# Routed experts: from dense units over every row to blocks of chosen rows behind the last pass

**Trace summary.** How to read it: one execution, slowest core, us unless ns; L and a number is a source line. 1 busy time by engine, 2 the same in 40 slices (tenths; PEclk the granted TensorE clock), 3 DMA queues, 4 the chain that set the end, 5 groups by cost and what they waited for, 6 DMA issues and landing times. The chain is left out here.

```text
span 3282.6 us, 47070 instructions
## 1 busy us (share of the span) xinstructions
PE 3133.6 (95%) x17568; PEld 1709.1 (52%) x17568; DVE 2269.5 (69%) x4227; ACT 1817.0 (55%) x2635; POOL 648.7 (20%) x1206
## 2 busy tenths in 40 slices
PE   6999989999999999999999999999999999999999
PEld 4545433278645453337864544334786454433487
DVE  6855688666685578856678457885667845798455
ACT  3565656753456665674355566566434656656632
POOL 0221010024122201012412120101341311110033
PEclk9999999999999999999999999999999999999999
DMA  3322022023131202111312120220232212021023
GB/s 138 50 34 46 1 33 37 11 66 113 32 58 30 41 1 39 30 35 61 111 35 45 24 40 1 41 38 26 75 97 43 40 23 38 12 38 30 11 86 98
DMA packets 124680, 148.57 MB, mean 45 GB/s; under 512 B 31576, under 2 KB 82112, under 8 KB 124172
## 3 DMA queue, kind: packets, MB, share of 16 engines
q1 hardware_dynamic: 124452, 145.56, 20.4%
HBM read 75.04 MB, written 4.46 MB: 24 GB/s over the span
## 5 line engine op out<-in xcount | busy, mean ns | idle before, releaser
L807 DVE TENSOR_REDUCE small<-psum 128x1 f32<-128x512 f32 (+6 forms) x1856 | 1127.8, 656 | 208.6 <-PE psum L657 188.5
L767 ACT ACTIVATE work<-psum 128x1024 f32<-128x1024 f32 (+5 forms) x1024 | 917.0, 935 | 409.5 <-PE psum L687 308.4
L657 PE MATMUL psum<-work 96*128 96x512 bf16 (+4 forms) x2688 | 645.2, 309 | 32.2 <-DVE small L807 17.2
L1984 PE MATMUL psum<-rounded_work 128*128 128x512 f32 x2592 | 594.8, 391 | 3.4 <-issue 3.4
L687 PE MATMUL psum<-work 99*128 99x512 bf16 (+4 forms) x2048 | 562.6, 358 | 16.2 <-ACT work L767 12.4
L1984 PEld LDWEIGHTS psum<-rounded_work 128*128 128x128 f32 x2592 | 486.0, 188 | 106.0 <-issue 5.2
L721 PE MATMUL psum<-work 128*32 128x512 f32 (+4 forms) x4480 | 508.4, 525 | 1.6 <-ACT work L767 1.4
L657 PEld LDWEIGHTS psum<-work 96*128 96x128 bf16 x2688 | 236.2, 97 | 522.7 <-DVE small L807 327.9
L687 PEld LDWEIGHTS psum<-work 99*128 99x128 bf16 (+1 forms) x2048 | 177.5, 97 | 199.0 <-ACT work L767 67.8
L2085 ACT CAST rounded_work<-work 128x512 fp32r<-128x512 f32 x144 | 89.4, 621 | 341.5 <-DVE work L2126 319.7
L823 DVE RECIPROCAL small<-psum 128x16 f32<-128x16 f32 x96 | 24.8, 258 | 271.5 <-PE psum L730 271.5
(11 more groups left out here) (292 smaller groups left out, 3777.2 us busy)
## 6 DMA issues: line engine op xcount, KB each, us to landing
work<-work SPq DMA_DIRECT2D x640, 96.0 KB, 3.0
work<-combine SPq DMA_DIRECT2D x64, 512.0 KB, 4.0
work<-in_w_gate SPq DMA_DIRECT2D x64, 128.0 KB, 3.5
work<-in_w_up SPq DMA_DIRECT2D x64, 128.0 KB, 3.4
work<-in_w_down SPq DMA_DIRECT2D x64, 128.0 KB, 3.7
work<-in_x SPq DMA_DIRECT2D x8, 512.0 KB, 4.5
out<-x SPq DMA_DIRECT2D x8, 512.0 KB, 2.9
work<-work SPq DMA_DIRECT2D x128, 14.4 KB, 1.9
```

What stands on the lines that cost most here:

```text
L657: ins = nc.tensor.matmul(dst[:, c * n:(c + 1) * n], A.q_pair[0:ROWS, slot, h, P * i:P * (i + 1)], A.k_of(pair, h)[0:ROWS, s0:s0 + n], star ...
L767: nc.scalar.activation(probs[0:size, n % A.places, :, 0:P * many], banks(2 * (n % 2), 2)[0:size, :, 0:P * many], ACT.Exp, scale=DH ** -0.5 ...
L807: nc.vector.tensor_reduce(tops[:, pair % 2, places[0]:places[-1] + 1:step], src, AX.X, ALU.max) \
L1984: ins = nc.tensor.matmul(dst, a_parts[i], b_parts[j], start=start and n == 0, stop=stop and n == 2, skip_group_check=True)
```

**Timings so far.**

| | before |
|---|---|
| median of three runs | 3284.05 us |
| profiled execution's own time beside its span | span 3282.6 us; the three runs gave 3284.05, 3287.02 and 3282.78 us |
| TensorE (PE) busy | 3133.6 us, 95% |
| VectorE (DVE) busy | 2269.5 us, 69% |
| ScalarE (ACT) busy | 1817.0 us, 55% |
| GpSimd (POOL) busy | 648.7 us, 20% |
| moved by DMA | 148.57 MB, mean 45 GB/s |

**Task.**

```python
def _L1_ffn_ref(x, router_w, router_bias, up_proj, gate_proj, down_proj, sh_gate, sh_up, sh_down):
    flat = x.reshape(Bb * Tt, D)                        # x is layer-normed; 4096 rows of 256
    logits = flat @ router_w.T                          # 16 experts
    topk_scores, topk_idx = jax.lax.top_k(logits + router_bias, 2)
    topk_scores = jax.nn.softmax(topk_scores, axis=-1)
    combine = zeros((N, 16)).at[arange(N)[:, None], topk_idx].add(topk_scores)
    up_all = einsum('nd,kde->nke', flat, up_proj)       # 256 -> 128 for each expert
    gate_all = einsum('nd,kde->nke', flat, gate_proj)
    hidden = silu(gate_all) * up_all
    down_all = einsum('nke,ked->nkd', hidden, down_proj)
    out = einsum('nk,nkd->nd', combine, down_all)
    sh_hidden = silu(flat @ sh_gate.T) * (flat @ sh_up.T)
    return (out + sh_hidden @ sh_down.T).reshape(Bb, Tt, D)
...
x = x + _L1_ffn_ref(_layernorm(x), ...)
```

**Patch.** In each pass only the shared expert is computed with the rows (4 units). The normalised rows are stored to a table in HBM ("rows"), the result so far to another ("base"). For each sequence the router's choices are ranked by expert with bf16 matmuls, and each of the 2048 (row, choice) pairs gets a slot in a table sorted by expert ("sorted", 47 blocks of 256 slots). 16 indirect DMAs of GpSimd, each of 128 rows of 258 words, put the rows there through 3 buffers. For a pass other than the last, this is done at the start of the next pass, ahead of GpSimd's and SyncE's other work of that pass; for the last pass, behind its shared units. Behind the last pass, 47 blocks are computed in plain f32: a block is loaded, ScalarE reads its expert's number and copies that expert's weights (128 x 768) to a buffer, PE turns the rows (4 transposes) and makes gate and up (4 matmuls of 256 columns) and down (2), and GpSimd sends the 256 result rows with two indirect DMAs to "chosen". At the end all pairs (8 MB) are read back, weighted and added to the bases by VectorE, and the 4 MB output is stored. The bases of the first three passes are read back during the blocks.

```diff
+BLOCK = 256
+BLOCKS = NE + (2 * B * T) // BLOCK - 1
+WIDTH = D + 2
+ROW_BUFFERS, GATHERED, HELD = 3, 4, 3
...
         def expert_sync(b):
...
+            for half in range(2):
+                sp.wait_ge(*at("vector_norm", "normed", "wide", HT * half + HT - 1))
+                nc.sync.dma_start(rows_of("rows", b, HT * half, HT * (half + 1)), xn[:, HT * half:HT * (half + 1), :]).then_inc(*up("rows_stored", by=16))
...
         def expert_tensor():
...
-            for u in range(2 * LAST + 2):
+            for u in range(UNITS):
...
         def expert_vector():
...
+            if more():
+                unit(1)
+                dve.wait_ge(*at("x_loaded", "next"))
+                dve.wait_ge(*at("second_x_loaded", "next"))
+                for i in range(NT):
+                    norm_stats(i, x_next[:, i, :])
+                norm_variance("next", 0, NT)
+                best_two()
+                unit(2)
+                norm_root("next", 0, NT)
+                dve.wait_ge(*at("rows_stored"))
+                for i in range(NT):
+                    norm_rows("next", i, x_next)
+                unit(3)
+            else:
+                best_two()
+                for u in range(1, UNITS):
+                    unit(u)
+                slots_vector("last")
+            weights_of_best()
...
+        def rank_tensor(tag, place):
+            totals = bank(place)[:, 0:(NT + 1) * NE].rearrange("p (i e) -> p i e", e=NE)
+            pe.wait_ge(*(at_before("unit_vector", "chosen_marked") if tag == "before" else at("unit_vector", "chosen_marked")))
+            nc.tensor.matmul(bank(place)[:, 0:NT * NE], earlier_bf[:, :], member, start=True, stop=False, skip_group_check=True)
+            for i in range(NT):
+                many = NT - i
+                ins = nc.tensor.matmul(totals[:, i + 1:i + 1 + many, :], ones_bf, spread(member[:, NE * i:NE * (i + 1)], 1, many),
+                                       start=False, stop=(i == NT - 1), skip_group_check=True)
...
+        def slots_vector(tag):
...
...
+        def rows_sync(tag, b, buffers):
+            sp.wait_ge(*(at_before("rows_stored") if tag == "before" else at("rows_stored")))
+            for n in range(2 * NT):
+                k = n % ROW_BUFFERS
+                if n >= ROW_BUFFERS:
+                    sp.wait_ge(*at(ROW_SENT[k], tag, n - ROW_BUFFERS))
+                nc.sync.dma_start(buffers[k][:, 0:D], io["rows"][b, P * (n // 2):P * (n // 2 + 1), :]).then_inc(*up(ROW_READ[k], tag, n, by=16))
+
+        def rows_gpsimd(tag, b, buffers):
...
+            for n in range(2 * NT):
+                i, j, k = n // 2, n % 2, n % ROW_BUFFERS
+                marks = buffers[k].bitcast(U32)
+                if n >= ROW_BUFFERS:
+                    pool.wait_ge(*at(ROW_SENT[k], tag, n - ROW_BUFFERS))
+                nc.gpsimd.tensor_copy(marks[:, D:D + 1], choice_index[:, NT * j + i:NT * j + i + 1])
+                pool_own(nc.gpsimd.tensor_scalar(marks[:, D + 1:D + 2], twice, float(2 * (T * b + P * i) + j), None, ALU.add))
+                pool.wait_ge(*at(ROW_READ[k], tag, n))
+                nc.gpsimd.indirect_dma_start(out=io["sorted"], out_offset=bass.IndirectOffsetOnAxis(ap=slots[:, NT * j + i:NT * j + i + 1], axis=0),
+                                             in_=buffers[k], in_offset=None, bounds_check=BLOCKS * BLOCK - 1, oob_is_err=False) \
+                    .then_inc(*up(ROW_SENT[k], tag, n, by=16))
...
+        def last_tensor():
...
+            for s in range(BLOCKS + 2):
+                if s < BLOCKS:
+                    pe.wait_ge(*at(PAIR_LANDED[s % GATHERED], s))
...
+                    for k in range(KD):
+                        for j in range(2):
+                            ins = nc.tensor.transpose(bank(s % 2)[:, BLOCK * k + P * j:BLOCK * k + P * (j + 1)],
+                                                      gathered[s % GATHERED][:, WIDTH * j + P * k:WIDTH * j + P * (k + 1)], ident[:, :])
+                    ins.then_inc(*up("unit_tensor", "block_spun", s))
+                n = s - 1
+                if 0 <= n < BLOCKS:
+                    pe.wait_ge(*at("unit_scalar", "block_turned", n))
...
+                            ins = nc.tensor.matmul(bank(2 + n % 2)[:, BLOCK * part:BLOCK * (part + 1)],
+                                                   weights[:, D * part + P * k:D * part + P * (k + 1)], block_x[n % 2][:, k, :],
+                                                   start=(k == 0), stop=(k == KD - 1), skip_group_check=True)
+                    ins.then_inc(*up("unit_tensor", "block_projected", n))
+                n = s - 2
+                if 0 <= n < BLOCKS:
+                    pe.wait_ge(*at("unit_vector", "block_multiplied", n))
...
+                    ins.then_inc(*up("unit_tensor", "block_down", n))
+
+        def last_scalar():
+            act.wait_ge(*at("experts_landed"))
+            for s in range(BLOCKS + 1):
+                if s < BLOCKS:
+                    act.wait_ge(*at(PAIR_LANDED[s % GATHERED], s))
+                    number = nc.scalar.value_load(gathered[s % GATHERED].bitcast(U32)[0:1, D:D + 1], min_val=0, max_val=NE - 1)
+                    if s >= HELD:
+                        act.wait_ge(*at("unit_tensor", "block_down", s - HELD))
+                    nc.scalar.copy(fetched[s % HELD], experts[:, bass.ds(number * (3 * D), 3 * D)])
+                    act.wait_ge(*at("unit_tensor", "block_spun", s))
+                    if s >= 2:
+                        act.wait_ge(*at("unit_tensor", "block_projected", s - 2))
+                    nc.scalar.copy(block_x[s % 2].rearrange("p k t -> p (k t)"), bank(s % 2)).then_inc(*up("unit_scalar", "block_turned", s))
+                n = s - 1
+                if n >= 0:
+                    act.wait_ge(*at("unit_tensor", "block_projected", n))
...
+                    nc.scalar.activation(block_silu[n % 2], bank(2 + n % 2)[:, 0:BLOCK], ACT.Silu).then_inc(*up("unit_scalar", "block_silu", n))
+
+        def last_vector():
+            for s in range(BLOCKS + 2):
+                if s < BLOCKS:
+                    k = s % HELD
+                    pairs = gathered[s % GATHERED].bitcast(U32).rearrange("p (two c) -> p two c", two=2)
+                    dve.wait_ge(*at(PAIR_LANDED[s % GATHERED], s))
+                    if s >= HELD:
+                        dve.wait_ge(*at(OUT_SENT[k], s - HELD))
+                    nc.vector.tensor_copy(destinations[k], pairs[:, :, D + 1]).then_inc(*up("unit_vector", "destined", s))
+                n = s - 1
+                if 0 <= n < BLOCKS:
+                    dve.wait_ge(*at("unit_scalar", "block_silu", n))
...
+                    nc.vector.tensor_tensor(block_hidden[n % 2], block_silu[n % 2], bank(2 + n % 2)[:, BLOCK:2 * BLOCK], ALU.mult).then_inc(*up("unit_vector", "block_multiplied", n))
+                n = s - 2
+                if 0 <= n < BLOCKS:
+                    dve.wait_ge(*at("unit_tensor", "block_down", n))
+                    if n >= HELD:
+                        dve.wait_ge(*at(OUT_SENT[n % HELD], n - HELD))
+                    nc.vector.tensor_copy(block_out[n % HELD], bank(6 + n % 2)).then_inc(*up("unit_vector", "block_out", n))
...
+            for c in range(8):
...
+                dve.wait_ge(*at(CHUNK_LANDED[c], c))
+                for j in range(2):
+                    for i in range(CHUNK):
...
+                        ins = nc.vector.scalar_tensor_tensor(out=bases[b][:, tile, :], in0=chunk[:, i, j, :], scalar=combined[b][:, j, tile:tile + 1],
+                                                             in1=bases[b][:, tile, :], op0=ALU.mult, op1=ALU.add)
...
+        def last_gpsimd():
+            for n in range(BLOCKS):
+                pool.wait_ge(*at("unit_vector", "destined", n))
+                pool.wait_ge(*at("unit_vector", "block_out", n))
+                for j in range(2):
+                    ins = nc.gpsimd.indirect_dma_start(out=io["chosen"], out_offset=bass.IndirectOffsetOnAxis(ap=destinations[n % HELD][:, j:j + 1], axis=0),
+                                                       in_=block_out[n % HELD][:, D * j:D * (j + 1)], in_offset=None, bounds_check=2 * B * T - 1, oob_is_err=False)
+                    ins.then_inc(*up(OUT_SENT[n % HELD], n, by=16))
...
+        def last_sync():
...
+            for s in range(BLOCKS):
+                if s >= GATHERED:
+                    sp.wait_ge(*at("unit_scalar", "block_turned", s - GATHERED))
+                    sp.wait_ge(*at("unit_vector", "destined", s - GATHERED))
+                nc.sync.dma_start(gathered[s % GATHERED], pairs[s]).then_inc(*up(PAIR_LANDED[s % GATHERED], s, by=16))
...
+            for c in range(8):
+                nc.sync.dma_start(chunks[c].rearrange("p (i c) -> p i c", i=CHUNK), picks[:, CHUNK * c:CHUNK * (c + 1), :]).then_inc(*up(CHUNK_LANDED[c], c, by=16))
...
         def gpsimd_program(b):
...
             out_gpsimd(own_heads, resident["out0_b"][:, :], x_next)
+            if b:
```

(122 more changed lines are left out.)

286 lines of the change are left out of this document (161 added, 125 removed).

**Outcome.** New time over old: 1.0898, so slower.

The kernel after takes 3581.48 us (median of four runs, 3578.02 to 3584.78), the kernel before 3285.53 us in the four runs beside them: a ratio of 1.0898, 95% interval 1.0883 to 1.0914. It is slower by 296 us where 3185 us was forecast.

A forecast was written before the change was run, and what follows sets the result against it. PE was taken as the bound in the routed units. 3284 us less 518 for removed matmuls, plus 24, 24, 40, 281 (block loop) and 50 (tail) gave 3185 us, range 3090 to 3275 us.

The forecast's parts named there:

- Removed matmuls: Routed units of four passes, PE-bound: 32 of 36 units a pass go at 4.05 us each, 518 us, all on the path.
- 8 us of work that is bare now: Three passes lose the shade in which VectorE normalised the next rows: an estimated 8 us each, 24 us added.
- 8 us at each pass's start: 16 scatters at 2 to 2.5 us nearly fit GpSimd's 40.13 us idle time; 8 us per pass, 24 us added.
- 40 us for bare slots and scatters in the last pass: Last pass: slots and scatters have no other work to hide behind, 40 us added.
- The block loop: 47 expert blocks: one scatter pair in flight makes a step 5.8 us, 273 us, plus 8 us to fill.
- 50 us of tail: At the end 12 MB are moved, by overlapped transfers doing better than 180 GB/s: 50 us added.
- The strongest way to a slower kernel: Indirect issue takes 2.4 us: step 8.2 us, blocks 393 us, pass scatters 15 us more, about 3342 us; slower 0.11.

**Why the prediction was wrong.**

The forecast was 3185 us; the kernel took 3581.48 us. What failed is the list of what the change adds: a DMA of the set-up was left out, so that its cost stood at nothing. The change fills its sorted table with blanks by one DMA of 12.4 MB (the fill), issued by SyncE behind the constants. The forecast adds up what the expert stage, the pass starts and the end gain and lose, and has no term for a single instruction in the set-up. It is the main cause of the outcome: with only the order of its dimensions changed, rows outside and the 47 blocks inside, the kernel took 3185.45 us, 396 us less and 3% under the kernel before. In the trace of the kernel after, PE stands still for 395.1 us of the first pass in a single wait.

The mechanism has two parts, and runs show both. First, the fill used one DMA engine of 16: DMA share 0.06 and 27 GB/s with 47 as its slowest dimension, share 0.12 and 54 GB/s in packets of the same 44 KB when 46 of the blocks were one DMA (the kernel took 3349.04 us), share 1.01 and 270 GB/s with 128 rows outside. The Trainium skill, page "DMA: Bandwidth & Descriptors", section "Why a DMA increments its semaphore by 16 and not by 1", states that a DMA is split over the largest number of engines up to 16 that divides the slowest dimension of both sides; by that rule 47 gives one, 46 two and 128 sixteen, and these three runs agree; a rule that takes only powers of two would give the same three numbers, and no run here tells them apart. Second, the occupied engine held up others. The head copies are the DMAs with which SyncE puts the queries and keys of a pair of heads in place for the score matmuls, and each has a part on every engine. The issue of the first held SyncE for 287.48 us, until 377 us; then 15 engines did their part at once (45 of its 48 rows of 2 KB and 15 semaphore writes), and the sixteenth part stood behind the fill, until about 490 us. Issued from ScalarE's queue behind the loads, the same fill still cost 340 us over the spread one (3525.5 us), with PE waiting 327.6 us for head copies. The same page of the Trainium skill, section "Issuing engines are not separate DMA queues", says that DMAs started by different engines run on the same 16 DMA engines; this run agrees: in 90 us of it the engine ran 53 packets of the fill and 57 of SyncE's queue, by turns. Each small packet so waited for one of 44 KB, about 1.7 us, and a head copy has four packets on that engine. With the fill issued from ScalarE's queue ahead of the loads too, the kernel took 3625.38 us, and an issue of SyncE took 13.29 us instead of 0.43 us, about eight such turns. What remains open is how many packets a queue holds before an issue has to wait.

Step by step, the terms that the forecast did have, against the trace of the kernel after:

- Removed matmuls, 32 of 36 units a pass at 4.05 us, less 8 us of work that is bare now, so 121.6 us for each of the first three passes. Right: in the first pass, from the first expert matmul to the next pass's start it took 157.2 us before and takes 34.2 us after, 123.0 us less.
- 8 us at each pass's start for 16 scatters ahead of GpSimd's and SyncE's own work. Too small, by more than half: PE waited 15.5 us for the head copies at the start of the second pass (0.5 us before the change), and from pass to pass the gain was 105.1 us (809.1 against 704.0 us) where the stage alone gave 123, so the start costs 18 us. A scatter took 2.36 us from one to the next on an undisturbed GpSimd, within the 2 to 2.5 us forecast, but 3 to 6.5 us in stretches of the pass's start (one issue took 3.54 us instead of 1.08); VectorE was busy for 21.36 of 24 us there, but also for 14.21 of 15 us just before, at 2.6 us a scatter, and what slowed GpSimd was not tried.
- 40 us for bare slots and scatters in the last pass. About right: the shared rows were done at 3231 us, the first block was read at 3266 us, 35 us.
- The block loop, from reading the waits: one scatter pair in flight, 5.8 us a step, 281 us in all. Right in its mechanism and in its sum: 5.72 us by the chain of waits, 274.8 us in all. With the fill spread over the rows and one more buffer for the destinations, so that a second pair could be in flight, the loop fell from 274.5 to 171.1 us and the kernel from 3185.45 to 3083.30 us. Two of the step's parts were off and cancelled: behind the second issue the landing took 1.44 us more and not 1.9, and GpSimd needed 0.75 us from VectorE's output copy to its first issue, where 0.8 us had been set for the signals and the two short VectorE operations (0.56 us) together. The estimate of a GpSimd issue, 1.2 us, was near: 0.98 us, and 1.28 us from one to the next.
- 50 us of tail. It was 36 us: 12.6 MB at 350 GB/s, not at 250.

That the sum without the fill, 3185 us, and the kernel with the fill spread, 3185.45 us, agree so closely is partly chance: the pass starts were 30 us too small in all, the last scatters, the loop and the tail 25 us too large, and the removed matmuls 4 us too small if the first three passes are alike.

The strongest way to a slower kernel was also named wrongly: a scatter issue twice as dear, 2.4 us. The issue was dearer nowhere in the loop; the loss sat in a DMA that the forecast never looked at.

**What to carry to other kernels.**

Price every DMA that a change adds, those of the set-up too, by its bytes and by the count of its slowest dimension: with 47 steps outside, 12.4 MB ran on one engine for 460 us, and every copy issued after it that needed that engine waited, in either queue. Exchanging two dimensions, so that a count divisible by 16 is outermost, made this one nine times as fast (50.5 us), and PE's wait went from 395.12 to 0.52 us. And in a pipelined loop find, for each buffer, the step in which it is freed and the step in which it is wanted: a buffer wanted a step after it is sent makes the round trip of a scatter the step of the loop, whatever the arithmetic costs.

**What the runs showed of the hardware.**

- One DMA engine moved 27 GB/s from HBM to HBM in packets of 44 KB, and two moved 54. All of them moved 270 GB/s, 17 per engine, but in packets of 2 KB; no run tells the effect of the packet size from that of using all engines.
- Another queue does not get past an occupied engine at its own speed: the engine took one packet of each queue by turns (53 of the fill and 57 of SyncE's in 90 us), so that a row of 2 KB waited for 44 KB of the fill. With the fill running from ScalarE's queue, SyncE's loads took 13.29 us each to issue instead of 0.43 us, though 15 engines were free.
- An indirect scatter of 128 rows of 1 KB held GpSimd for 0.98 us and had landed 2.4 us after its issue began; with other engines busy at a pass's start an issue took up to 3.54 us.
- PE's granted clock read 0.50 (1.2 GHz) in the windows in which PE stood still after it had worked, and 0.98 (nearly all at 2.4 GHz) from 500 to 550 us, after the work had come back at 496 us; with the fill ahead of the loads, it read 1.00 in the 300 us ahead of PE's first instruction. In the block loop it was 0.89 with PE busy 67% of the window and 0.98 with PE busy 94%, so the loop that waited less also ran at the higher clock.
